# Key projections of two 64-wide attentions: two batches' keys as one block of 154 moving columns, with the batch loop written out

### Which function is being tuned?

```python
# x (8, 128, 128), ctx (8, 77, 128); every attention sees layernorm(x)
def L0_attention(q, ctx, Wq, Wk, Wv, Wo, mask):         # Wq, Wk, Wv: 128 x 1024
    Q = (q @ Wq).reshape(b, 128, 16, 64)
    K = (ctx @ Wk).reshape(b, 77, 16, 64)
    V = (ctx @ Wv).reshape(b, 77, 16, 64)
    Q, K = rope(Q), rope(K)
    attn = einsum('bqhd,bkhd->bhqk', Q / 8, K)
    attn = softmax(where(mask == 0, -INF, attn))
    return einsum('bhqk,bkhd->bqhd', attn, V).reshape(b, 128, 1024) @ Wo

def L1_attention(x, ctx, w_kv, w_q, w_out1, w_out2, gamma):
    k, v = split(ctx @ w_kv); q = x @ w_q               # 16 heads of 64, no rotation
    out = relu(softmax(q k^T / 8) v @ w_out1) @ w_out2
    return layernorm(out) * gamma

x = x + tanh(g_xattn[n]) * L{n}_attention(layernorm(x), ctx, ...)     # n = 0..3
x = x + tanh(g_ffn[n]) * L{n}_experts(layernorm(x), ...)
```

### Which lines change?

Keys are projected for two batches at once. A fill of keys takes two stationary blocks (four heads) and 154 moving columns, the contexts of both batches of a pair, where it took four blocks (eight heads) and the 77 columns of one batch. So batch b's turn projects half of the heads for the pair (b + 1) // 2: heads 0 to 7 of batches 0 and 1 ahead of everything (a turn "-1" of key fills alone), heads 8 to 15 in batch 0's turn, and so on; the last batch's turn has no key fills. The key tiles hold a pair (`pairs`), and there are two of them; the second shares its memory (`spare`) with the first two experts' weights of layer 2, whose load moves from the start of the program to the end of the second attention. All steps of the three attentions are written out, so the loop and the copy `cb` are gone. The helper `key_slot` says which pair and heads a turn projects, `roped_to` how many rotations are then done. The third attention's key projection stays as it was.

```diff
+        self.ahead = [f for f, (kind, _) in enumerate(fills) if kind in ("k", "ks")]
...
-        kM = [sb(f"kM{j}", [128, H, K]) for j in range(2)]
+        spare = sb("spare", [128, 2 * H * K])
+        pairs = [sb("pairs", [128, 2, H, K])[:, :, :, :], spare[:, :].rearrange("p (b h k) -> p b h k", b=2, h=H)]
+        kM = [pairs[0][:, j, :, :] for j in range(2)]
...
-        cb = [sb(f"cb{j}", [D, K]) for j in range(2)]
...
-        we = {n: [sb(f"we{n}{j}", [128, row[n]]) for j in range(2)] for n in range(3)}
+        we = {n: [sb(f"we{n}{j}", [128, row[n]]) for j in range(2)] for n in range(2)}
+        we[2] = [spare[:, row[2] * j:row[2] * (j + 1)] for j in range(2)]
...
                 if n == 2:
                     after(sp, attn[1].use("Y", 0, B - 1))
+                    for j in range(2):
+                        for name, columns in EXPERT_PARTS[2].items():
+                            sp.dma_start(we[2][j][:, columns], A["L2_experts"][j][:, columns]).then_inc(sem(f"ld_{name}_2{j}"), 16)
...
+            for f in m.ahead:
+                project(-1, 1, f)
             for f in range(len(m.fills)):
                 project(0, 0, f)
             begun()
-            for s in (0, 1):
+            for s in range(B + 1):
                 step(s, s % 2)
-            with eng.Fori(1, B // 2 - 1) as i:
-                for j in range(2):
-                    step(2 * i + j, j)
-            for s in range(B - 2, B + 1):
-                step(s, s % 2)
+
+        def key_slot(b, part):
+
+            return (b + 1) // 2, 4 * (2 * ((b + 1) % 2) + part)
+
+        def roped_to(b, pair):
+
+            order = {-1: (1, 3), B - 1: (0, 2)}.get(b, (0, 1, 2, 3))
+            return (4 + 6 * b if b >= 0 else 0) + sum(1 + p % 2 for p in order[:order.index(pair) + 1])
...
-                else:
-                    rhs, width = (xb, S) if kind[0] == "q" else (cxb, K)
+                elif kind[0] == "q":
                     for i in range(4):
                         o = part * 512 + i * 128
-                        last = nc.tensor.matmul(bank[:, i * width:(i + 1) * width], w[f"L{n}{kind}"][:, o:o + 128], rhs,
+                        last = nc.tensor.matmul(bank[:, i * S:(i + 1) * S], w[f"L{n}{kind}"][:, o:o + 128], xnT[:, b, :],
                                                 start=True, stop=True)
+                else:
+                    pair, heads = key_slot(b, part)
+                    for i in range(2):
+                        o = 64 * (heads + 2 * i)
+                        last = nc.tensor.matmul(bank[:, 2 * i * K:2 * (i + 1) * K], w[f"L{n}{kind}"][:, o:o + 128],
+                                                cxT[:, 2 * pair:2 * pair + 2, :], start=True, stop=True)
...
-                                                        kM[j][:, h:h + 2, :], start=True, stop=True)
+                                                        pairs[b // 2 % 2][:, b % 2, h:h + 2, :], start=True, stop=True)
...
-                if f == 0 and not isinstance(b, int):
...
-                    for k in m.PROJECTED:
-                        v.wait_ge(filled[k], m.before(k, b - 1))
-                    v.tensor_scalar(cb[j][:, :], one(cxT, b), 1.0, None, ALU.mult).then_inc(sem(f"cb{n}"), 1)
...
-                        v.tensor_copy(kM[j][p_, 8 * part + e:8 * part + 8:2, :],
-                                      bank[p_, 0:4 * K].rearrange("p (n t) -> p n t", n=4)).then_inc(done, 1)
+                        v.tensor_copy(pairs[pair % 2][p_, :, heads + e:heads + 4:2, :],
+                                      bank[p_, 0:4 * K].rearrange("p (n b t) -> p b n t", n=2, b=2)).then_inc(done, 1)
...
-                            g_.tensor_tensor(kM[j][p_, 8 * part + e:8 * part + 8:2, :], r[p_, 0, :, 0:K], r[p_, 1, :, 0:K], ALU.add)\
+                            owner, heads = key_slot(b, part)
+                            two = [r[p_, i, :, 0:K].rearrange("p (n b) t -> p b n t", n=2) for i in range(2)]
+                            g_.tensor_tensor(pairs[owner % 2][p_, :, heads + e:heads + 4:2, :], two[0], two[1], ALU.add)\
                               .then_inc(sem("roped"), 1)
...
-                g.memset(kM[j][:, :, :], 0.0).then_inc(done, 1)
+                g.memset(pairs[j], 0.0).then_inc(done, 1)
```

More of the change, by code:

```diff
@@ L88, in __init__ @@
         self.start = list(start)
-        self.first = [sum(self.bank(("F", f)) == k for f in range(len(fills))) for k in range(8)]
+        self.ahead = [f for f, (kind, _) in enumerate(fills) if kind in ("k", "ks")]
+        self.first = [sum(self.bank(("F", f)) == k for f in self.ahead + list(range(len(fills)))) for k in range(8)]
         self.each = [sum(self.bank(s) == k for s in self.slots) for k in range(8)]
@@ L95, in there @@
     def there(self, slot, step):
-        return not isinstance(step, int) or 0 <= step - slot[2] < B
+        last = B - 1 if slot[0] == "F" and slot[1] in self.ahead else B
+        return 0 <= step - slot[2] < last
     def before(self, bank, step):
         base = self.start[bank] + self.first[bank]
[L102 to L105, removed]
+        return base + sum(self.bank(s) == bank and self.there(s, e) for e in range(step) for s in self.slots)
     def use(self, kind, n, b):
@@ L110, in use @@
         step, bank = b + slot[2], self.bank(slot)
-        if isinstance(step, int) and step < 0:
-            return bank, self.start[bank] + sum(self.bank(("F", f)) == bank for f in range(n))
+        if step < 0:
+            earlier = [f for f in self.ahead if step == -1 or f < n] + (list(range(n)) if step == -1 else [])
+            return bank, self.start[bank] + sum(self.bank(("F", f)) == bank for f in earlier)
         earlier = [s for s in self.slots[:self.slots.index(slot)] if self.bank(s) == bank and self.there(s, step)]
@@ L249, in build @@
         tile_hidden = [hT[1][:, k, :].rearrange("p (n t) -> p n t", n=4) for k in range(2)]
-        homes = [kM[j][:, :, :].rearrange("p h k -> p (h k)") for j in range(2)]
+        homes = [kM[j].rearrange("p h k -> p (h k)") for j in range(2)]
         homes += [tile[:, :, :].rearrange("p n t -> p (n t)") for tile in (qT[0], qT[1], oT[0])]
@@ L420, in build @@
         want("f3", lng[:, :], A["L3_ffn_ln"])
-        for n in (1, 2):
-            for j in range(2):
-                for name, columns in EXPERT_PARTS[n].items():
-                    want(f"{name}_{n}{j}", we[n][j][:, columns], A[f"L{n}_experts"][j][:, columns])
+        for j in range(2):
+            for name, columns in EXPERT_PARTS[1].items():
+                want(f"{name}_1{j}", we[1][j][:, columns], A["L1_experts"][j][:, columns])
         late_plan = [(w["L1q"][:, :], A["L1_xattn_w_q"]),
@@ L660, in step @@
                 for k, slot in enumerate(m.slots):
-                    if k and slot[0] == "S" and isinstance(s, int):
+                    if k and slot[0] == "S":
                         extra(s, slot[1] - 1)
@@ L668, in step @@
                             work(kind, n, s - late, (parity + late) % 2)
-                if isinstance(s, int):
-                    extra(s, NG - 1)
+                extra(s, NG - 1)
+            for f in m.ahead:
+                project(-1, 1, f)
             for f in range(len(m.fills)):
@@ L689, in project @@
                 bank = fill(pe, use)
-                if n == 0 and isinstance(b, int) and b == 0:
+                if n == 0 and b <= 0:
                     loaded(pe, f"w0{kind}")
-                xb, cxb = one(xnT, b), one(cxT, b)
                 if kind == "v":
-                    if isinstance(b, int):
-                        context = cxT[:, b, :]
-                    else:
-                        pe.wait_ge(sem(f"cb{n}"), b - 2)
-                        context = cb[j][:, :]
                     width = 512 if m.wide else D
-                    last = nc.tensor.matmul(bank[0:K, 0:width], context, w[f"L{n}v"][:, part * 512:part * 512 + width],
+                    last = nc.tensor.matmul(bank[0:K, 0:width], cxT[:, b, :], w[f"L{n}v"][:, part * 512:part * 512 + width],
                                             start=True, stop=True)
                 elif kind == "qk":
-                    nc.tensor.matmul(bank[:, 0:S], w["L3q"][:, :], xb, start=True, stop=True)
-                    last = nc.tensor.matmul(bank[:, S:S + K], w["L3k"][:, :], cxb, start=True, stop=True)
-                else:
-                    rhs, width = (xb, S) if kind[0] == "q" else (cxb, K)
+                    nc.tensor.matmul(bank[:, 0:S], w["L3q"][:, :], xnT[:, b, :], start=True, stop=True)
+                    last = nc.tensor.matmul(bank[:, S:S + K], w["L3k"][:, :], cxT[:, b, :], start=True, stop=True)
+                elif kind[0] == "q":
                     for i in range(4):
                         o = part * 512 + i * 128
-                        last = nc.tensor.matmul(bank[:, i * width:(i + 1) * width], w[f"L{n}{kind}"][:, o:o + 128], rhs,
```

(30 more changed lines are left out.)

### Where does the old version spend its time?

How to read it: one execution, slowest core, us unless ns; L and a number is a source line. 1 busy time by engine, 2 the same in 40 slices (tenths; PEclk the granted TensorE clock), 3 DMA queues, 4 the chain that set the end, 5 groups by cost and what they waited for, 6 DMA issues and landing times.

```text
span 734.2 us, 14055 instructions
## 1 busy us (share of the span) xinstructions
PE 638.8 (87%) x4639; PEld 540.0 (74%) x4639; DVE 414.8 (57%) x1311; ACT 299.9 (41%) x818; POOL 166.5 (23%) x211
## 2 busy tenths in 40 slices
PE   5999999969979999986999888999998787876296
PEld 4788888757967788765898667899987454555286
DVE  4877777764667566785434646211134577686232
ACT  1243333332034545433443011544442688871164
POOL 5533333310030000122120303121201312224234
PEclk9999999998999999978899756899999698986599
DMA  8500000003149800000114000010100000000462
GB/s 269 137 2 1 1 0 0 2 20 103 37 99 218 169 1 0 1 0 1 26 41 159 15 1 0 7 53 29 57 15 0 1 2 0 1 1 22 123 185 84
DMA packets 33688, 34.55 MB, mean 47 GB/s; under 512 B 8160, under 2 KB 26972, under 8 KB 33637
## 3 DMA queue, kind: packets, MB, share of 16 engines
q1 hardware_dynamic: 31301, 30.22, 15.7%
q10 hardware_dynamic: 1472, 2.10, 0.9%
q0 software_dynamic: 864, 1.59, 0.6%
HBM read 23.59 MB, written 10.76 MB: 47 GB/s over the span
## 4 chain that ended last, share of the span: by engine, by line
PE 68%; DVE 14%; ACT 6%; issue 4%; DMA 4%; POOL 2%; SPq 1%; ACTq 1%; POOLq 0%; DVEq 0%
PE bank L1231 15%; PE bank L709 10%; PE bank L720 6%; PE bank L756 5%; PE bank L771 4%; PE bank L764 4%; PE bank L700 3%; PE bank L1211 3%; PE bank L1213 3%; PE bank L1212 3%; ACT pr L961 3%; DVE xn L536 2%; DVE pr L861 2%; DVE stats L514 2%; PE bank L650 1%
## 5 line engine op out<-in xcount | busy, mean ns | idle before, releaser
L1231 PEld LDWEIGHTS bank<-we,hT 128*128 128x128 f32 x1024 | 121.1, 194 | 3.2 <-DMA we<-in_L_experts 0.7
L1231 PE MATMUL bank<-we,hT 128*128 128x128 f32 x1024 | 121.5, 278 | 0.5 <-DMA we<-in_L_experts 0.5
L1389 DVE SCALAR_TENSOR_TENSOR x<-bank,r_cb,x 128x128 f32<-128x128 f32 x192 | 54.1, 344 | 117.8 <-PE bank L1231 117.6
L529 POOL TENSOR_TENSOR rstd<-ve,exponent 128x1 f32<-128x1 f32 (+1 forms) x56 | 34.6, 618 | 296.6 <-DVE ve L519 296.6
L1298 ACT ACTIVATE hT<-bank,we 128x512 f32<-128x512 f32 x96 | 64.5, 688 | 81.1 <-PE bank L1213 81.0
L974 ACT ACTIVATE pT<-bank 77x512 f32<-77x512 f32 x96 | 56.4, 588 | 79.3 <-PE bank L764 79.0
L764 PE MATMUL bank<-ident,pr 128*77 128x128 f32 x384 | 61.9, 286 | 15.3 <-DVE pr L861 15.2
L764 PEld LDWEIGHTS bank<-ident,pr 128*77 128x77 f32 x384 | 47.8, 156 | 30.9 <-issue 20.2
L756 PE MATMUL bank<-kM,qT 128*128 128x154 f32 x256 | 49.8, 318 | 7.1 <-DVE sc L893 6.0
L861 DVE TENSOR_TENSOR pr<-pr,rc 128x308 f32<-128x308 f32 x96 | 52.8, 550 | 0.1
L756 PEld LDWEIGHTS bank<-kM,qT 128*128 128x128 f32 x256 | 37.3, 196 | 13.9 <-DVE sc L893 7.6
(11 more groups left out here) (258 smaller groups left out, 1224.4 us busy)
## 6 DMA issues: line engine op xcount, KB each, us to landing
sent<-far SPq DMA_DIRECT2D x1, 8514.0 KB, 42.5
we<-in_L_experts SPq DMA_DIRECT2D x16, 256.0 KB, 2.7
hT<-in_L_experts SPq DMA_DIRECT2D x15, 256.0 KB, 3.0
we<-in_L_experts SPq DMA_DIRECT2D x24, 128.0 KB, 2.1
wide_weights<-in_L_experts SPq DMA_DIRECT2D x1, 2048.0 KB, 7.7
kM<-sent SPq DMA_DIRECT2D x8, 129.0 KB, 3.0
wide_weights<-in_L_xattn_w_kv ACTq DMA_DIRECT2D x2, 512.0 KB, 6.7
qT<-sent SPq DMA_DIRECT2D x6, 129.0 KB, 2.5
```

What stands on the lines that cost most here:

```text
L1231: last = nc.tensor.matmul(bank[:, t * D:(t + 1) * D], h[:, nb, t * S:(t + 1) * S], we[n][j][:, offset + nb * D:offset + (nb + 1) * D], sta ...
```

### How long did it take before?

| | |
|---|---|
| time, median of 3 runs | 737.39 us (734.07 to 739.23) |
| the profiled execution's own time | 735.91 us |
| its span | 734.2 us |
| busy: TensorE matmul / weight load | 638.8 us (87%) / 540.0 us (74%) |
| busy: VectorE / ScalarE / GpSimd | 414.8 us (57%) / 299.9 us (41%) / 166.5 us (23%) |
| chain that ended last | TensorE 68%, VectorE 14%, ScalarE 6%, issue 4%, DMA 4% |

### What was predicted before the run?

TensorE was taken to bound the kernel in both 64-wide attentions. 17 us saved, less 6 us for starts, plus 1 us for written-out steps, made 12 us: 737.4 to about 725 us, range 715 to 735.

### Did it help?

New time over old: 0.9858, so faster.

| | before | after |
|---|---|---|
| time, median | 736.14 us | 722.71 us |
| range | 734.07 to 739.23 us | 721.22 to 731.21 us |
| ratio, with its 95% interval | | 0.9858 (0.9815 to 0.9901) |
| span of the profiled execution | 734.2 us | 719.5 us |

The account below looks back on a forecast made before the run.

Parts of the forecast that it names:

- 77 columns don't cover their weight load: Key projections of both 64-wide attentions: a 77-column record costs 129 ns, against about 1 ns a column in the value projection.
- 17 us of TensorE time: In both 64-wide attentions, 192 paired records each save 64 to 106 ns: 12 to 20 us, likeliest 17.
- 6 us for the starts: Longer starts: 4 us lost in the first attention, 1 us in the second, 1 us less gained in the last batch.
- 1 us for the written-out steps: Writing out the attentions' steps saves the context copies and loop handling, about 1 us.
- The way to the other side: First attention: VectorE and GpSimd rotation sets the pace, longer start paid fully, longer code stalls fetching; near 742 us, slower 0.05.

### Why was the prediction right, and where two of its terms were not?

The forecast was 725 us, 12 us less than 737; measured were 722.71 us, 13.4 us less by the medians. The direction and the size hold. The sum was 17 us of TensorE work saved by pairing the keys, less 6 us for longer starts, plus 1 us for written-out steps, and that the total came so close is in part luck. The pairing was put at 17 - 6 = 11 us and gave 5.7 us (728.36 us with the steps written out alone, 722.71 us with the keys paired too); the writing out was put at 1 us and gave 7.1 us. The two misses cancel.

**The main cause.** Two things bring the gain, of about equal weight. The first is the writing out of the steps: alone, with no keys paired, it brought the kernel from 735.47 to 728.36 us. It acts in the third attention (layer 3, heads of 8), whose keys aren't paired and which became 82.1 - 75.4 = 6.7 us shorter with the whole change. The second is the pairing of keys: in the two 64-wide attentions, where TensorE is busy nearly all the time (36.00 of 36 us and 69.59 of 70 us in the middle of each), batches became 1.35 us shorter (17.5 to 16.16 us) and 0.65 us shorter (14.5 to 13.9 us), 14.8 us in all from first scores to last batch, of which longer starts took 7.3 us back (3.26 us and 4.06 us). By the times the second is less sure than the first: three of the four times with paired keys lie below all five without (725.89 to 728.92 us), and one lies above them (731.21 us).

**"77 columns don't cover their weight load": right.** A float32 matmul leaves two records in the trace. Eight 77-column records held TensorE 0.85 us, 106 ns each, and four 154-column records 0.52 us, 130 ns each. With the key projections widened from 77 to 128 columns a batch grew by 0.13 us only, 4 ns a record. The Trainium skill, "TensorE: Matmul & The Clock Gate", section "LDWEIGHTS (loading the stationary operand)", puts a weight load at its columns divided by 1.2, in ns, which gives an estimate of 107 ns for 128 columns. The trace agrees: its 77-column records follow each other at 106 ns.

**17 us of TensorE time: right in kind, a little high.** By busy time a record was said to fall from twice 129 ns to between 152 and 194 ns, 64 to 106 ns saved. The pace of batches gives 1.35 us / 16 records = 84 ns in the first attention and 0.65 us / 8 = 81 ns in the second, near the middle of that range, and 14.8 us in all. Busy time divided by the number of records isn't the pace: a fill of eight is shown as busy for 1.01 us, though the next group starts 0.85 us after it. The start of a fill to the start of the next group on the timeline is the better measure.

**6 us for the starts: the sum nearly right, its parts not.** 4 us were put on the first attention, 1 us on the second and 1 us on its last batches. The first measured 3.26 us: TensorE waited 2.08 us for the key weights (before, 0.69 us for the normed tokens at that place) and, at the first scores, 2.33 us for GpSimd's rotated keys (before, 0.51 us). The doubled zeroing, for which 2.18 us more of GpSimd were counted, cost nothing at the first scores. GpSimd finished it at 5.87 us, and the layer norm behind it began 0.5 us later than before (6.05 instead of 5.52 us), but TensorE waited for the key weights until 11.88 us anyway. The second was the mis-sized term, 4.06 us instead of 1: the keys ahead of batch 0 have to be copied out of PSUM by VectorE, which was still at the expert layer's last outputs and the layer norm. TensorE waited 2.88 us for these copies, and the granted clock fell to 1.2 GHz meanwhile, so that the next three fills took 3.59 instead of 1.95 us. With these copies given to ScalarE, the stretch from the normed tokens to the first scores went from 13.83 us back to the 9.44 us of before. The last batches lost nothing: in the first attention the turn that projects batch 7 became 3.4 us shorter, 17.5 to 14.15 us, having no keys to project.

**1 us for the written-out steps: the step that failed.** The prediction took the loop's price to be its copies and its handling. In the third attention (layer 3, heads of 8) it was an encounter of two engines: in each of four looped batches a division on VectorE, 0.47 us elsewhere, began 0.11 to 0.49 us behind a 2.26 us instruction of GpSimd and took 2.1 to 2.5 us. With the steps written out the two begin within 0.02 us, the division mostly keeps its 0.47 us (GpSimd's instruction is 0.35 us longer instead), and the batch takes 9.25 us instead of 10.56 us. That is 1.3 us in each of batches 2, 3 and 5, 4.0 us. Batch 4 has a long division in both kernels (after the change it takes 2.58 us, having begun 0.02 us behind GpSimd as the short ones do) and was 1.7 us shorter, batch 1 was 1.0 us shorter. These 2.7 us go with the granted clock, a mean of 0.73 before and 0.85 after in batch 4, and of 0.83 before and 1.00 after in batch 1, so they are not clean evidence for the order of the two engines. In the kernel with the steps written out alone, none of whose divisions was long, the attention took 74.6 us. Two tiny VectorE instructions, 0.21 us together, put ahead of that division in the changed kernel brought the 2.5 us divisions back in all four batches, the third attention back to 82.1 us, and the median time from 722.71 to 727.26 us (the times of the two kernels overlap, and the traced execution with the delay was one of its slowest, 731.47 us). So the cost is the order of starting. Why the looped VectorE came later was not tried. The trace shows its first instruction after a batch's first score matmul starting 0.09 to 0.46 us later than in the written-out steps (in batch 2, 0.89 us after the matmul's start instead of 0.72 us), and the mask of that instruction is addressed by a register in the loop.

The Trainium skill, "SBUF — State Buffer", section "Who interferes with whom", says that a VectorE instruction with two SBUF inputs contends with a GpSimd instruction that reads SBUF, that the shared ports are an exclusive lock, and that the order of issue decides who blocks. The trace agrees in both directions: VectorE takes about 2 us more when it is 0.08 us or more late, ending 0.33 us behind GpSimd however late it was, and GpSimd takes 2.61 us instead of 2.26 us when VectorE gets in. Starts 0.02 us apart go either way, so the trace doesn't tell which of the two was issued first there.

**The way to the other side did not open.** It was that the rotation on VectorE and GpSimd would set the first attention's pace and that longer code would stall on its fetching. In 36 us of that attention VectorE's busy time rose from 28.28 to 30.92 us, GpSimd's from 12.19 to 13.18 us, and TensorE's stayed at 36.00 us. In the chain of work that ended last, the time in which an engine waited for nothing that the profile shows is 3% of the span, 4% before, so no cost of the longer code shows there.

**What stays open.** Between the second attention and the third the changed kernel is 2.3 us shorter, and behind the third 1.7 us longer, with the same arithmetic there. In the traces of the other four kernels the first of these stretches took 253.3 to 256.2 us and the second 80.5 to 83.6 us (256.8 and 80.2 us before), so neither difference can be put down to the change. Only one execution of each kernel was traced. How often two starts 0.02 us apart go the other way in the rest is not known; it may be part of why times of one kernel spread by up to 10 us, which was not tried.

### What carries over to other kernels?

Where the moving columns take TensorE less time than the load of the weights before them, put more columns behind each stationary block. Read the saving from the pace of whole batches, and don't expect it in full: work moved ahead of a pipeline is paid at its start, at the engine that empties the banks there. When a forecast comes true, check its terms one by one, since two of them can miss in opposite directions. Before charging a loop with overhead, compare the same instruction inside and outside it; one that takes five times its length points to another engine. A change that shifts two engines by 0.1 us against each other can be worth as much as the one that was meant, and it can be lost again as easily.

### What did the runs show of the hardware?

- A VectorE product of two SBUF tensors, 0.47 us, took 2.1 to 2.5 us when GpSimd's 2.26 us product had started 0.08 to 0.49 us before it, and ended 0.33 us behind GpSimd's in all eight such cases. When it started 0.02 us behind, it kept its 0.47 us in 21 of 22 cases over the six traces, with GpSimd at 2.61 us, and took 2.58 us in one.
- A float32 matmul record against 128 stationary columns took 106 ns of TensorE's time in a row of eight with 77 moving columns and about 4 ns more with 128, but 130 ns in a row of four with 154.
